# Four-layer model: the first layer's experts on rows sorted by expert, woven with head mixing, and the last layer's residue-ordered values by transfers

**Trace summary.** One profiled execution on the slowest core, in us unless ns is written; L12 is line 12 of the kernel. 1 busy time (PEld: TensorE's weight loads), 2 busy tenths in 40 slices (PEclk: granted clock), 3 DMA queues, 4 the chain that ended last, 5 costly groups with the idle time before them and its releaser, 6 DMA issues. The chain is left out here.

```text
span 2062.4 us, 31178 instructions
## 1 busy us (share of the span) xinstructions
PE 1526.7 (74%) x9486; PEld 813.4 (39%) x9486; DVE 1288.9 (62%) x3164; ACT 825.8 (40%) x1858; POOL 550.3 (27%) x425
## 2 busy tenths in 40 slices
PE   3888788848676655522765977657999999999797
PEld 2333333323352222220222852224566665666443
DVE  3666666652339999863774557765666676766433
ACT  1333333311323323201784347723555555555332
POOL 0555555503035666347220015520000000000000
PEclk9999999969989989855898999978999999999899
DMA  4000000011261221074122532101000000000100
GB/s 133 1 0 0 0 0 0 0 40 43 74 205 61 75 67 61 11 234 140 30 40 46 144 88 60 37 13 37 4 4 4 4 0 4 4 4 1 38 0 20
DMA packets 71543, 88.98 MB, mean 43 GB/s; under 512 B 11056, under 2 KB 52240, under 8 KB 70224
## 3 DMA queue, kind: packets, MB, share of 16 engines
q1 hardware_dynamic: 66352, 77.60, 12.8%
q0 software_dynamic: 5120, 10.50, 1.7%
HBM read 63.82 MB, written 24.25 MB: 43 GB/s over the span
## 5 line engine op out<-in xcount | busy, mean ns | idle before, releaser
L689 DVE TENSOR_REDUCE negmax<-ps 128x1 f32<-128x1024 f32 (+7 forms) x256 | 183.5, 746 | 70.7 <-PE ps L604 37.7
L1754 ACT ACTIVATE probs<-masked,negmax 128x256 f32<-128x256 f32 (+1 forms) x256 | 143.9, 562 | 193.5 <-DVE negmax L1826 193.5
L652 ACT ACTIVATE probs<-ps,negmax 128x1024 f32<-128x1024 f32 (+7 forms) x256 | 187.5, 740 | 55.9 <-DVE negmax L689 55.8
L1262 POOL TENSOR_TENSOR drive<-du,b_spread 128x1024 f32<-128x1024 f32 x64 | 150.4, 2355 | 185.8 <-DMA b_spread<-b_rows 106.4
L604 PE MATMUL ps<-Q,K 128*128 128x512 bf16 (+3 forms) x384 | 106.4, 347 | 110.7 <-ACT probs L652 71.8
L1208 PE MATMUL ps<-read,ident 128*128 128x512 f32 x256 | 133.4, 647 | 58.1 <-DVE read L1288 58.1
L1284 DVE TENSOR_TENSOR_SCAN state<-ps,drive 128x1024 f32<-128x1024 f32 x64 | 146.6, 2290 | 15.8 <-ACT ps L1246 9.1
L765 POOL MEMSET combT<- 128x2048 bf16 x2 | 3.6, 1805 | 557.9 <-POOLq L1578 538.4
L984 DVE TENSOR_TENSOR gu<-act_g,ps 128x512 f32<-128x512 f32 x88 | 60.3, 685 | 129.3 <-PE ps L947 112.1
L1683 PE MATMUL ps<-ident,probs 128*128 128x128 f32 x640 | 123.4, 291 | 13.9 <-ACT farT L1762 11.3
L943 PE MATMUL ps<-xnT,wg 128*128 x240 | 131.2, 630 | 3.1 <-PEq L719 3.1
(11 more groups left out here) (300 smaller groups left out, 3186.9 us busy)
## 6 DMA issues: line engine op xcount, KB each, us to landing
b_spread<-b_rows SPq DMA_DIRECT2D x32, 512.0 KB, 3.6
w<-in_L_w SPq DMA_DIRECT2D x32, 256.0 KB, 3.9
dispatch<-zero_rows SPq DMA_DIRECT2D x6, 1024.0 KB, 9.0
xb<-dispatch SPq DMA_DIRECT2D x24, 256.0 KB, 3.1
results<-yo SPq DMA_DIRECT2D x24, 256.0 KB, 2.4
qk_parts<-parts SPq DMA_DIRECT2D x8, 384.0 KB, 2.9
Q<-qk_parts SPq DMA_DIRECT2D x48, 64.0 KB
K<-qk_parts SPq DMA_DIRECT2D x48, 64.0 KB
```

Of the source, the lines that this page charges most:

```text
L652: nc.scalar.activation(probs[:, u % PR, jt * P:T], src, ACT.Exp, bias=negmax[:, u % PR:u % PR + 1], accum_out=total[:, u % PR:u % PR + 1]) ...
L689: nc.vector.tensor_reduce(negmax[:, u % PR:u % PR + 1], src, AX.X, ALU.max, negate=True).then_inc(mx, 1)
L1262: nc.gpsimd.tensor_tensor(drive[:, e % 2, k, :], t.du[:, k, b * T:(b + 1) * T], bsp[:, e, :], ALU.mult).then_inc(drived, 1)
L1754: nc.scalar.activation(probs[qt % 2][h][:, 0:m], masked[h][:, 0:m], ACT.Exp, bias=negmax[:, u:u + 1], accum_out=total[:, u:u + 1]).then_in ...
```

**Starting point.**

| what | before |
|---|---|
| median of 3 runs | 2065.6 us |
| profiled execution, its time | 2064.24 us |
| span of the profiled execution | 2062.4 us |
| PE / DVE / ACT / POOL busy over the span | 74% / 62% / 40% / 27% |
| mean granted TensorE clock | 0.911 |
| hidden tile of the first layer's experts written, first and last | 53.7 and 421.8 us |
| 300 to 350 us (first layer): PE, DVE, ACT, POOL busy | 40.28, 33.34, 18.20, 27.23 us of 50 |
| 1600 to 1650 us (last layer): PE, DVE, ACT, POOL busy | 47.32, 33.10, 25.53, 0 us of 50 |

**Computes.**

```python
# layer 0, attention: mixing of heads inside one token (16 heads of 8)
q = rope(xn @ Wq + bq); k, v = split((xn @ Wdown + bdown) @ Wup + bup); k = rope(k)
att = softmax(einsum('bthd,btgd->bthg', q, k) / sqrt(8))
out = einsum('bthg,btgd->bthd', att, v).reshape(B, T, D) @ Wout + bout
# layer 0, experts: D 128, F 344, E 8, top K 2
topk_w, topk_idx = top_k(xt @ Ws + bs, 2); combine = one_hot(topk_idx) weighted by softmax(topk_w)
h = silu(einsum('td,edf->tef', xt, Wg)) * einsum('td,edf->tef', xt, Wu)
out = einsum('ted,te->td', einsum('tef,efd->ted', h, Wd), combine)
# layer 3, attention: 16 heads of 64
pos = arange(S); diff = abs(pos[None, :] - pos[:, None])
allowed = (pos // 64 equal) | ((diff > 0) & (diff % 4 == 0) & (diff <= 256))
attn = softmax(q k^T / 8 + where(allowed, 0, -inf)); out = (attn @ v) @ w_o
```

**Change tried.** In the last layer the residue-ordered values are no longer projected and copied from PSUM: 16 transfers a round move them from the values' tile, and the first product that reads them waits for these. In the first layer a routing pass of the kind that the third layer uses gives each token's two rows a slot among 40 blocks of 128 rows, each block of one expert. GpSimd sends the rows to DRAM by 32 indirect transfers after it has rotated the first pair, 40 blocks are computed (gate, value, turn, down), their results are stored, fetched by 32 indirect transfers and added with their weights. The blocks stand between the halves of steps 6 to 71 of the 88 steps of head mixing, at most one a step. The score products move from GpSimd to VectorE. The diff, cut to its core (the routing pass gets a second kind for the softmax, and its table of zeros is filled in twice as many pieces):

```diff
-        return nc.gpsimd.tensor_tensor(prod[:, e], q, k, ALU.mult)
+        return nc.vector.tensor_tensor(prod[:, e], q, k, ALU.mult)
...
+    def rotate(pool, i):
+        if i == 0:
+            pool.wait_ge(loaded, ALL)
+        for e in range(2):
+            n = (i * 2 + e) * 2
+            pool.wait_ge(biased, i * 2 + e + 1)
+            where = (i * 2 + e) % (T // P)
+            c = cos[:, where:where + 1, :].to_broadcast([P, HEADS, HD])
+            sn = sin[:, where:where + 1, :].to_broadcast([P, HEADS, HD])
+            v = lambda t: t.rearrange("p (h d) -> p h d", d=HD)
+            for j in range(2):
+                nc.gpsimd.tensor_tensor(v(rc[:, e, j, :]), v(proj[:, e, 2 * j, :]), c, ALU.mult)
+                last = nc.gpsimd.tensor_tensor(v(rs[:, e, j, :]), v(proj[:, e, 2 * j + 1, :]), sn, ALU.mult)
+            last.then_inc(roped, 1)
+            pool.wait_ge(roped, n + 1)
+            if i:
+                pool.wait_ge(multp, i * 2 + e - 1)
+            nc.gpsimd.tensor_tensor(qk[:, e], rc[:, e], rs[:, e], ALU.add).then_inc(roped, 1)
+    def weigh(pool, i):
+        for e in range(2):
+            pool.wait_ge(expd, i * 2 + e + 1)
+            weigh_product(e).then_inc(wmp, 1)
...
+            if (step, late) == (3 + 2 * e, False):
+                dve.wait_ge(roped, (i * 2 + e + 1) * 2)
+                dve.wait_ge(vec, base)
+                scores_product(e).then_inc(multp, 1)
...
-        PROJ = [(which, c) for which in "qkvr" for c in range(2)]
+        PROJ = [(which, c) for which in "qkv" for c in range(2)]
         NPROJ = len(PROJ)
-        IN_SLOT = [[0], [1], [2], [3], [4, 5], [], [6], [7]]
+        IN_SLOT = [[0], [1], [2], [3], [4], [5], [], []]
...
+            def regroup(n, b):
+                sp.wait_ge(copied, n * NPROJ + NPROJ)
+                if not isinstance(n, int) or n >= 2:
+                    sp.wait_ge(av, n * KT - KT)
+                for r in range(STRIDE):
+                    for t in range(STRIDE):
+                        sp.dma_start(VR[b][RES * t:RES * (t + 1), :, r, :],
+                                     V[b][RES * r:RES * (r + 1), t:KT:STRIDE, :]).then_inc(regrouped[b], 16)
...
+            regroup(0, 0)
+            for hp in range(PAIRS):
+                if hp < PAIRS - 1:
+                    sp.wait_ge(projected, hp * 2 * NPROJ + 2 * NPROJ)
+                    sp.dma_start(w[:], W["wqkv"][hp + 1]).then_inc(wloaded, 16)
+                regroup(hp * B + 1, 1)
+                if hp < PAIRS - 1:
+                    regroup(hp * B + 2, 0)
...
-                        if which == "v":
-                            rows = xr[:, b * T + (4 * c + k) * P:b * T + (4 * c + k + 1) * P]
-                        else:
-                            rows = g.xnT[:, b * T + c * CH + k:b * T + (c + 1) * CH:STRIDE]
+                        rows = xr[:, b * T + (4 * c + k) * P:b * T + (4 * c + k + 1) * P]
...
+                    pe.wait_ge(regrouped[b], (n // B) * MOVES + MOVES)
...
-                if which == "k":
-                    nc.vector.tensor_copy(K[b][:, c * CH:(c + 1) * CH], ps[:, bank, :]).then_inc(copied, 1)
-                else:
-                    nc.vector.tensor_copy(VR[b][:, c], ps[:, bank, :].rearrange("p (r d) -> p r d", d=P)).then_inc(copied, 1)
+                nc.vector.tensor_copy(K[b][:, c * CH:(c + 1) * CH], ps[:, bank, :]).then_inc(copied, 1)
...
+def mix_and_experts(nc, g, r, W, w, wd, wloaded, hidden, experts, blocks, dispatch, results, sent, got, back):
+    s = open_scope(nc, g)
+    ps = g.ps
+    GB, UB, XT, AT, YB = 0, 1, 2, 3, 4
+    FT = -(-hidden // P)
+    WIDE = FT * P
+    size = lambda j: min(P, hidden - j * P)
+    QUADS, SLOTS = blocks // 4, 4
+    TOP = 2
+    MOVES = TOP * TILES
+    GROUP = 8
+    BEGIN, END = 6, 72
+    with s.ctx:
+        side = head_mixing(nc, g, s, W)
+        xb = s.sb("xb", [P, SLOTS, 4, D])
+        xT = s.sb("xT", [P, 2, 4 * P])
+        act_g = s.sb("act_g", [P, 2, hidden])
+        a = s.sb("a", [P, 2, WIDE])
+        aT = s.sb("aT", [P, 2, WIDE])
+        yo = s.sb("yo", [P, 2, 4, D])
...
+        block = s.ctx.enter_context(nc.Block())
+        rows = lambda table, n: table[n * 4 * P:(n + 1) * 4 * P, :].rearrange("(k p) d -> p k d", p=P)
+        at_step = [[] for _ in range(8 * PAIR_STEPS)]
+        for n in range(blocks):
+            at_step[BEGIN + n * (END - BEGIN) // blocks].append(n)
+        @block.sync
+        def _(sp):
+            side.sync(sp)
+            sp.wait_ge(wloaded[0], 16 * wloaded[1])
+            for half in range(2):
+                sp.wait_ge(sent[half], 16 * MOVES // 2)
+            for q in range(SLOTS):
+                sp.dma_start(xb[:, q], rows(dispatch, q)).then_inc(xl[q], 16)
+            for q in range(QUADS):
+                if q + SLOTS < QUADS:
+                    sp.wait_ge(turned, q + 1)
+                    sp.dma_start(xb[:, q % SLOTS], rows(dispatch, q + SLOTS)).then_inc(xl[q % SLOTS], 16)
+                sp.wait_ge(ycopied, q + 1)
+                sp.dma_start(rows(results, q), yo[:, q % 2]).then_inc(ystored[q % 2], 16)
+            for e in range(2):
+                sp.wait_ge(ystored[e], 16 * QUADS // 2)
+        @block.gpsimd
+        def _(pool):
+            nc.gpsimd.memset(a[:, :, hidden:WIDE], 0.0).then_inc(acleared, 1)
+            def fetch(first, last):
+                for e in range(2):
+                    pool.wait_ge(ystored[e], 16 * QUADS // 2)
+                for n in range(first, last):
+                    k, i = n // TILES, n % TILES
+                    turn, half = n // GROUP // 2, n // GROUP % 2
+                    if n % GROUP == 0 and turn:
+                        pool.wait_ge(got[half], 16 * GROUP * turn)
+                    nc.gpsimd.indirect_dma_start(back[:, n, :], None, results,
+                                                 bass.IndirectOffsetOnAxis(ap=r.slot[:, k, i:i + 1], axis=0)).then_inc(got[half], 16)
+            for i in range(TILES // 2):
+                side.rotate(pool, i)
+                if i == 0:
+                    for n in range(MOVES):
+                        tile, k = n // TOP, n % TOP
+                        turn, half = n // GROUP // 2, n // GROUP % 2
+                        if n % GROUP == 0 and turn:
+                            pool.wait_ge(sent[half], 16 * GROUP * turn)
+                        nc.gpsimd.indirect_dma_start(dispatch, bass.IndirectOffsetOnAxis(ap=r.slot[:, k, tile:tile + 1], axis=0),
+                                                     g.xn[:, tile, :], None).then_inc(sent[half], 16)
+                if i == TILES // 2 - 1:
+                    fetch(0, MOVES // 2)
+                side.weigh(pool, i)
+            fetch(MOVES // 2, MOVES)
+        @block.tensor
+        def _(pe):
+            owners = {}
+            def load_owners(q):
+                owners[q] = nc.values_load_multi_w_load_instructions(r.owner[0:1, 4 * q:4 * q + 4], engines=[mybir.EngineType.PE],
+                                                                     min_val=0, max_val=experts - 1)[1]
+            def turn_rows(q):
+                pe.wait_ge(xl[q % SLOTS], 16 * (q // SLOTS + 1))
+                if q:
+                    pe.wait_ge(tcopied, q)
+                for k in range(4):
+                    mm = nc.tensor.transpose(ps[:, XT, k * P:(k + 1) * P], xb[:, q % SLOTS, k], g.ident[:])
+                mm.then_inc(turned, 1)
+            def up_proj(n):
+                q, k = n // 4, n % 4
+                pe.wait_ge(tcopied, q + 1)
+                if n:
+                    pe.wait_ge(ad, n)
+                e = owners[q][k]
+                rowsT = xT[:, q % 2, k * P:(k + 1) * P]
+                nc.tensor.matmul(ps[:, GB, 0:hidden], rowsT, w[:, 0, bass.ds(e * hidden, hidden)], start=True, stop=True).then_inc(up, 1)
+                nc.tensor.matmul(ps[:, UB, 0:hidden], rowsT, w[:, 1, bass.ds(e * hidden, hidden)], start=True, stop=True).then_inc(up, 1)
+            def turn_hidden(n):
+                pe.wait_ge(ad, n + 1)
+                if n:
+                    pe.wait_ge(acopied, n)
+                for j in range(FT):
+                    mm = nc.tensor.transpose(ps[:, AT, j * P:(j + 1) * P], a[:, n % 2, j * P:(j + 1) * P], g.ident[:])
+                mm.then_inc(aturned, 1)
+            def down_proj(n):
+                q, k = n // 4, n % 4
+                pe.wait_ge(acopied, n + 1)
+                if k == 0 and q >= 2:
+                    pe.wait_ge(ycopied, q - 1)
+                e = owners[q][k]
+                for j in range(FT):
+                    mm = nc.tensor.matmul(ps[:, YB + q % 2, k * P:(k + 1) * P], aT[0:size(j), n % 2, j * P:(j + 1) * P],
+                                          wd[0:size(j), j, bass.ds(e, 1), :].rearrange("h a d -> h (a d)"),
+                                          start=(j == 0), stop=(j == FT - 1))
+                mm.then_inc(down, 1)
+            def work(n):
+                q, k = n // 4, n % 4
```

(200 more changed lines are left out.)

10 lines of the change are left out of this document (5 added, 5 removed).

**Predicted.** TensorE was taken to bound both layers before, and the mixing chain the first layer afterwards. 2065.6 us less 55 (last layer) plus 20 (first layer) gave 2030 us, between 1975 and 2072; faster 0.76, same 0.11, slower 0.13.

**Effect.** The edit cost 0.54% of the run time.

The changed kernel takes 2077.97 us (median of four runs, 2076.03 to 2079.69) against 2068.06 us before (four runs, one more than in the table above, 2064.25 to 2071.99). The ratio estimated from the runs is 1.0054, 95% interval 1.0036 to 1.0072; the two medians alone give 1.0048. The kernel is a little slower, where 2030 us was forecast.

What follows compares the result with a forecast made beforehand.

Steps and rivals of the forecast that it cites:

- The last layer would gain 55 us: Last layer: dropping the residue-ordered value product frees 68 us, its copy wait 12.7 us; a third given back, 55 us kept.
- What sets the steps that lose their product: Last layer, a round's last two steps: VectorE and the chain score, maximum, exp set them, so a third was given back.
- A pair of token tiles would take 32 us bare and 40 woven: First layer, mixing chain: about 32 us bare, about 40 with expert blocks; 6 us less than before, 48 over eight pairs.
- The products of one block: First layer, TensorE: gate, value, turns and down product take 3.1 us a block; 40 blocks, 125 us instead of 320.
- The transfers would cost 33 us in the first pair, 26 at the end, and 9 for the additions, 68 in all: First layer, GpSimd: 64 indirect moves at 1.28 us; sends cost about 33 us, fetches some 26, 32 additions 9.
- The first layer would lose 20 to 25 us: First layer: shorter pairs save 48 us, against transfers, additions and about 5 us for routing; net loss 20 to 25 us.
- the saving by the shorter pairs, with routing taken off: First layer: pairs 6 us shorter save 48 us over eight; routing costs about 5 us.
- The strongest way to the other side: First layer: woven blocks' latency not hidden, pairs 46 us or more, layer loses 75 us: 2085 us; slower overall given 0.13.

**Why the prediction was wrong.**

The main cause: the first layer became 34.5 us slower, because its 64 indirect transfers and the additions behind them stand alone on the path and cost 73 us, while the rest of that layer's rewrite saved only 38 us (419.9 us before, 381.5 us with the transfers and additions left out). The last layer gained only 22.9 us against that, not the 55 us that I had counted on. 34.5 and 1.1 less 0.8 and 22.9 is the 12 us by which the span grew. A loss in the first layer was forecast, 20 us of it; of some 47 us between forecast and outcome, 32 are the last layer's and 14.5 the first layer's.

- **The last layer would gain 55 us: this is the step that failed.** I had taken the product that disappears and the wait for its copy (68 us of TensorE over the layer and 12.7 us) and given back a third. With the last layer's part alone that layer fell by 39 us (677.0 to 638.1) and the kernel to 2026.16 us; in the whole change it fell by 22.9. Two things were missing, some 16 us each.
  - *What sets the steps that lose their product.* I named VectorE and the chain from scores to exponentials; it was the one buffer for turned probabilities. TensorE waited 0.96 us there, twice a round, for ScalarE's copy of the head before. With a second buffer in these steps they shrank from 3.1 and 2.9 us to 2.6 and 2.5, the last layer fell from 654.1 to 632.2 us, and the kernel took 2057.10 us instead of 2077.97. Part of that is clock: with one buffer the granted clock fell to about half of full speed behind these waits in five rounds, and the next two steps took about 5.0 us each instead of 3.0 and 4.6; with the second buffer, and also with three spare products in each of these steps, it did not fall there. It had fallen in the same way before the change, in seven rounds, so the clock is not what the forecast lacked.
  - *Where the loop's code lies.* In the whole change VectorE idled about 3 us at each of the six times that its loop goes back to its start, with nothing to wait for but instruction packets (34 in 400 us, 5 where the idle time is absent). 80 tiny instructions ahead of the loop took this away: the layer went from 654.1 to 637.0 us, the kernel to 2059.64 us. The Trainium skill, "Runtime: NRT & Kernel Launch", "Instruction fetch mechanics", says that a taken branch to code outside the small window that an engine holds makes it fetch that code before it goes on; the 34 packets and the idle time agree, and the runs add that the same loop, moved, has 5 packets and no such idle time.
- **A pair of token tiles would take 32 us bare and 40 woven: right.** Without expert blocks a pair took 33.4 us, with them 41.0. The products of one block, estimated at 3.1 us, kept TensorE busy for 4.0 us (159 us for the 40, in a layer whose mean granted clock was 0.78 of full speed); the sum did not use that figure.
- **The transfers would cost 33 us in the first pair, 26 at the end, and 9 for the additions, 68 in all: right in the sum.** Leaving them out saved 35 us in the first pair and 42 from the eighth pair on, while the six pairs between took 5 us longer: 73 in all. The end was 7 us dearer than forecast, and some of the closeness of the sum is luck.
- **The first layer would lose 20 to 25 us: right in kind, 10 us too little.** The terms of that forecast add up to 25, of which the sum took 20. The transfers were 5 us dearer than the 68; the saving by the shorter pairs, with routing taken off, came to 38 us where I had 43 (48 less 5).
- **The strongest way to the other side was blocks whose latency is not hidden, at 46 us a pair: it did not happen.** The time ended on the slower side by the last layer's small gain.

What stays open: which property of its position makes the loop fetch its code again. The runs show two kinds of position, not the rule. The second buffer and the moved loop were not tried together, so that they add up to the missing 32 us is not shown. The first layer's time also differs by up to 4.5 us between kernels that share its code, so differences of that size are not explained here; the runs without transfers and without blocks are one execution each.

**What to carry to other kernels.**

Price a removed product by what its step waits for without it, not by its busy time: one shared buffer held two steps of every round at about 3 us, and a second buffer in these steps was worth 21 us. Transfers that an otherwise idle engine issues one after another are on the path if all work waits for the last of them, as here at both ends of a layer; ask what else could run in that time. When a loop whose code did not change gets slower, look for idle time marked "issue" at its start and for instruction packets before explaining it by the change.

**What the runs showed of the hardware that was not expected.**

GpSimd slows down beside VectorE's score products. Timeline of the kernel after, VectorE and GpSimd:

```profile
194.33 2.28 DVE L320 TENSOR_TENSOR prod<-qk 128x2048 f32<-128x2048 f32 x1
194.49 2.43 POOL L340 TENSOR_TENSOR rc<-proj,cos 128x128 f32<-128x128 f32 x1 [2.58 <-DVE proj L357]
...
200.13 2.29 DVE L320 TENSOR_TENSOR prod<-qk 128x2048 f32<-128x2048 f32 x1
...
200.74 6.95 POOL L327 TENSOR_TENSOR prod<-prob,proj 128x2048 f32<-128x2048 f32 x1 [1.77 <-ACT prob L282]
...
208.50 5.43 POOL L327 TENSOR_TENSOR prod<-prob,proj 128x2048 f32<-128x2048 f32 x1 [0.81 <-ACT prob L282]
```

The weighting that overlaps a score product takes 6.95 us, the one that doesn't 5.43; a rotation product that takes 0.45 us elsewhere takes 2.43 us. It is so throughout the layer: the six of the 16 weightings that overlap a score product took 6.90 to 7.35 us, the other ten 5.34 to 5.44, although other work of VectorE, its reductions above all, ran beside most of these; and in each of the eight pairs one rotation product took 2.43 us beside a score product. GpSimd loses nearly the whole overlap (1.5 us of 1.68, 2.0 of 2.12), while the score product keeps its 2.28 us. Moving the score products to VectorE thus gave GpSimd back less than their 4.5 us each. That the overlap is the cause is read from the times alone and was not tried by itself.
